# A routed layer's expert stage: fetched for in the stage before, its overflow blocks added in pairs

### What is the reference?

```python
def _L0_ffn_ref(x, Wg, W1, W2, W3, Ws1, Ws2, Ws3):      # D 512, H 256, E 32, TOP_K 4
    xf = x.reshape(T, D)                                 # T = 2048
    scores = jax.nn.softmax(xf @ Wg, axis=-1)
    weights, indices = jax.lax.top_k(scores, TOP_K)
    ...
    C = CAP_FACTOR * P // E                              # 1024 places for each expert
    y = jnp.zeros_like(xf)
    for e in range(E):
        pos = jnp.nonzero(pair_expert == e, size=C, fill_value=P)[0]
        ...
        xg = xf[tok]
        out = swiglu(xg, W1[e], W2[e], W3[e]) * w[:, None]
        y = y.at[tok].add(out)
    z = swiglu(xf, Ws1, Ws2, Ws3)
    return (y + z).reshape(B, S, D)
```

### Which lines change?

It has two parts. First, the pairs of the near blocks, the first two gathers and the first four experts' weights are fetched by the second stage's programs, into buffers that both stages share; in the last group the routing steps come ahead of a part of the shared expert's, and the table of far blocks is made between the first products of the third stage instead of ahead of them. Second, far blocks are taken in twos. A matrix `same` holds 1 where a row of the second block has the same token as a row of the first; the second block's rows, times that matrix, are added to the first block's in PSUM, and the second block's rows so merged get an index out of bounds, which its add skips. Both adds are then issued together. Far slots that hold no pair now also have an index out of bounds. The pair's weight is applied ahead of the down product. SyncE's step of the far loop fetches pairs after a wait for an earlier add than before, and then weights.

```diff
 # second stage, SyncE: last group, and after it
+                if not more:
+                    sp.wait_ge(v_done.sem, v_done.value(g, G))
+                    sp.wait_ge(qk_done.sem, qk_done.value(g, CQ))
+                    for v in range(RING):
+                        sp.dma_start(shared.w_raw[:, v, :], W_expert[v]).then_inc(shared.weights_landed[v], 16)
...
+            sp.wait_ge(scattered.sem, scattered.value(NG - 1, 16 * G * TOPK))
+            sp.dma_start(shared.near_pair[:].rearrange("p n two -> p (n two)"), pair_of_slot[0:FAR].rearrange("(p n) two -> p (n two)", p=P))\
+                .then_inc(shared.near_landed, 16)
 # second stage, GpSimd: far slots start out of bounds; two gathers at the end
-            nc.gpsimd.iota(empty_far[:, :, 0].rearrange("p (a n) -> p a n", a=2), pattern=[[0, 2], [1, P]], base=TOKENS, channel_multiplier=0)
+            nc.gpsimd.iota(empty_far[:, :, 0].rearrange("p (a n) -> p a n", a=2), pattern=[[0, 2], [1, P]], base=2 * ROWS_OUT, channel_multiplier=0)
...
+            pool.wait_ge(shared.near_landed, 16)
+            pool.nop(nofuse=True)
+            for j in range(EARLY):
+                pool.indirect_dma_start(shared.xg[:, j, :], None, normed_out, bass.IndirectOffsetOnAxis(ap=shared.near_pair[:, j, 0:1], axis=0))\
+                    .then_inc(shared.gathered[j], 16)
 # second stage, VectorE, last group
+                    choose(g)
+                    hidden_low(g, 0)
+                    place(g)
+                    shared_inner(g, 1)
+                    hidden_low(g, 1)
 # second stage, TensorE, last group
+                    shared_up(g, 2, 0, ks=range(KD // 2))
+                    rank_pairs(g)
+                    shared_up(g, 2, 0, ks=range(KD // 2, KD))
 # third stage, SyncE, far loop
-            def step(n, u, i):
-                fetch_weights(n + RING, u % RING)
-
-                sp.wait_ge(added, n * 16 + 16 * STATIC)
-                sp.nop(nofuse=True)
-                fetch_pair(n + ROWS - 1, (u + ROWS - 1) % ROWS)
+            def step(n, v, i):
+
+                sp.wait_ge(added, n * 16 + 16 * (STATIC + LEAD + 2 - FAR_ROWS))
+                sp.nop(nofuse=True)
+                fetch_pairs(n + LEAD, (v + LEAD) % FAR_ROWS)
+                fetch_weights(n + RING, v % RING)
+                fetch_weights(n + RING + 1, (v + 1) % RING)
+            def fetch_pairs(n, v):
                 rows = pair_of_slot[bass.ds(table_row(n), P), :]
-                sp.dma_start(far_pair[:, u, :], rows).then_inc(pair_landed[u], 16)
+                sp.dma_start(far_pair[:, v, :], rows).then_inc(pairs_landed[v // 2], 16)
+                sp.dma_start(first_pairs[:, v // 2, :], rows.rearrange("(one p) two -> one (p two)", one=1).to_broadcast([P, 2 * P]))\
+                    .then_inc(pairs_landed[v // 2], 16)
+                sp.dma_start(far_pair[:, v + 1, :], pair_of_slot[bass.ds(table_row(n + 1), P), :]).then_inc(pairs_landed[v // 2], 16)
 # third stage, GpSimd, far loop
-            def step(n, u, i):
-                a = (u + AHEAD) % ROWS
-                gather_far(n + AHEAD, a, i * 16 + 16 * ((u + AHEAD) // ROWS + 1))
-                add_far(n, u)
+            def step(n, v, i):
+                for k in (AHEAD, AHEAD + 1):
+                    gather_far(n + k, (v + k) % FAR_ROWS, i * 48 + 48 * ((v + k) // FAR_ROWS + 1))
+                pool.wait_ge(y_done.sem, y_done.value(n, STATIC + 2))
+                pool.wait_ge(match_steps.sem, match_steps.value(i * (FAR_ROWS // 2) + v // 2, 4))
+                pool.wait_ge(added, n * 16 + 16 * STATIC)
+                pool.nop(nofuse=True)
+                add_far(v % ROWS, far_pair[:, v, 0:1])
+                add_far((v + 1) % ROWS, second_to[:, v // 2:v // 2 + 1])
 # third stage, ScalarE, far loop
-                act.wait_ge(pair_landed[u], i * 16 + 16)
-                y_out(j, u, far_pair[:, u, 1:2].bitcast(F32), j * 16 + 16 * (2 - u % 2 - ROWS))
+                h_high(j + 1, (v + 1) % ROWS)
+                x_high(j + 4, (v + 4) % ROWS)
+
+                second_out(j + 1, (v + 1) % ROWS, j * 16 + 16 * (2 - ROWS))
+                w2_high(n + E + 2, (v + 2) % RING, j)
+                w13_high(n + E + 4, (v + 4) % RING, i * 64 + 16 * (E // RING + 1 + (v + 4) // RING), j + 2)
+                gate_of(j + 3, (v + 3) % ROWS)
+                first_out(i * (FAR_ROWS // 2) + v // 2, v % ROWS)
+                h_high(j + 2, (v + 2) % ROWS)
 # third stage, VectorE
+            def match(n, v, i):
+                p = i * (FAR_ROWS // 2) + v // 2
+                dve.wait_ge(pairs_landed[v // 2], i * 48 + 48)
+                V.tensor_copy(second_token[:], far_pair[:, v + 1, 0:1]).then_inc(match_steps.sem, 1)
+
+                dve.wait_ge(y_done.sem, y_done.value(n, STATIC - 2))
+                dve.wait_ge(match_steps.sem, match_steps.value(p, 1))
+                V.tensor_scalar(same[:, v // 2 % 2, :], first_pairs[:, v // 2, :].rearrange("q (p two) -> q p two", two=2)[:, :, 0],
+                                second_token[:], None, ALU.is_equal).then_inc(match_steps.sem, 1)
+                dve.wait_ge(match_steps.sem, match_steps.value(p, 2))
+                V.reduce_max(in_first[:], same[:, v // 2 % 2, :], AX.X).then_inc(match_steps.sem, 1)
+                dve.wait_ge(match_steps.sem, match_steps.value(p, 3))
+                dve.wait_ge(added, n * 16 + 16 * (STATIC + 2 - FAR_ROWS))
+                V.scalar_tensor_tensor(second_to[:, v // 2:v // 2 + 1], in_first[:], float(2 * ROWS_OUT), far_pair[:, v + 1, 0:1],
+                                       ALU.mult, ALU.add).then_inc(match_steps.sem, 1)
...
             grant(dve, xT_lo_done, h_steps, hT_lo_done)
+            w13_low(0, 0)
             x_low(0, 0)
-            w13_low(0, 0)
             x_low(1, 1)
             w2_low(0, 0)
+            dve.wait_ge(setup, 1)
+            count_blocks()
             x_low(2, 2)
             w13_low(1, 1)
             inner(0, 0)
+            place_blocks()
             h_low(0, 0)
             inner(1, 1)
+            write_table()
 # third stage, TensorE
+            def merge(j, v, p):
+                pe.wait_ge(match_steps.sem, match_steps.value(p, 2))
+                pe.wait_ge(y_done.sem, y_done.value(j, 1))
+                nc.tensor.matmul(down[0][:], same[:, v // 2 % 2, :], y[:, (v + 1) % ROWS, :], start=False, stop=True).then_inc(merged.sem, 1)
...
-            def step(n, u, i):
+            def step(n, v, i):
                 j = n + STATIC
-                turn_x(j + 3, (u + 3) % ROWS, i * 16 + 16 * (STATIC // ROWS + 1 + (u + 3) // ROWS))
-                go_up(j + 2, (u + 2) % ROWS, n + E + 2, (u + 2) % RING)
-                turn_h(j + 1, (u + 1) % ROWS)
-                go_down(j, u, n + E, u % RING)
+                turn_x(j + 3, (v + 3) % ROWS, i * 32 + 16 * (STATIC // ROWS + 1 + (v + 3) // ROWS))
+                go_up(j + 2, (v + 2) % ROWS, n + E + 2, (v + 2) % RING)
+                turn_h(j + 1, (v + 1) % ROWS)
+                go_down_far(j, n, v % ROWS, v % RING)
+                turn_x(j + 4, (v + 4) % ROWS, i * 32 + 16 * (STATIC // ROWS + 1 + (v + 4) // ROWS))
+                go_down_far(j + 1, n + 1, (v + 1) % ROWS, (v + 1) % RING)
+                go_up(j + 3, (v + 3) % ROWS, n + E + 3, (v + 3) % RING)
+                merge(j, v, i * (FAR_ROWS // 2) + v // 2)
+                turn_h(j + 2, (v + 2) % ROWS)
```

More of the change, by code:

```diff
@@ L13 @@
 from contextlib import ExitStack
+from dataclasses import dataclass
 import concourse.bass as bass
@@ L784 @@
 NG = B // G
+HE = 256
+KH = HE // P
+W13 = KD * 2 * HE
+W2 = KH * D
 TOKENS = B * P
@@ L801 @@
 ROWS = 2 * RING
-NBLOCKS = 56
-TURNS = NBLOCKS // ROWS
+EARLY = 2
+FAR_ROWS = 2 * ROWS
+NBLOCKS = 64
+TURNS = NBLOCKS // FAR_ROWS
 def self_attention_and_routing(nc, x1_in, W_qkT, W_vT, W_g, W_s13, W_s2, ident_in, before_in, normed_out, acc_out,
-                               pair_of_slot, expert_count):
+                               pair_of_slot, shared, W_expert):
     CQ = 2 * D // P
@@ L813, in self_attention_and_routing @@
         m = Memory(nc, stack, "sa")
+        wqk = [m.sb("wqk_hi", [P, KD, 2 * D], F32R), m.sb("wqk_lo", [P, KD, 2 * D], F32R)]
+        wv = [m.sb("wv_hi", [P, KD, D], F32R), m.sb("wv_lo", [P, KD, D], F32R)]
+        probs = m.sb("probs", [P, H, P])
+        probsT = m.sb("probsT", [P, H, P])
+        ident, before, expert_count = shared.ident, shared.before, shared.expert_count
         with nc.sbuf_tensor("sa_k_hi", [P, KD, G * P], F32R) as k_hi, nc.sbuf_tensor("sa_k_lo", [P, KD, G * P], F32R) as k_lo, \
@@ L879, in self_attention_and_routing @@
         empty_far = acc[:, 1, :].bitcast(I32).rearrange("p (n two) -> p n two", two=2)
-        empty_near = m.sb("empty_near", [P, STATIC, 2], I32)
+        empty_block = mixed[0:1, 0:2 * P].bitcast(I32).rearrange("p (n two) -> p n two", two=2)
+        empty_near = shared.near_pair
         SCALE = float(D) ** -0.5
@@ L985, in _ @@
```

(130 more changed lines are left out.)

101 lines of the change are left out of this document (54 added, 47 removed).

### What did one profiled run look like?

The page is one execution under the profiler, slowest core; times in us unless marked ns, Lnnn a source line. Parts: engine busy times, 40 slices in busy tenths (PEclk is TensorE's granted clock), DMA queues, the critical chain, the costliest instruction groups (busy, mean ns, idle before and its releaser), DMA issues. The chain is left out here.

```text
span 1652.9 us, 25718 instructions
## 1 busy us (share of the span) xinstructions
PE 1482.7 (90%) x7276; PEld 1203.7 (73%) x7276; DVE 1092.6 (66%) x1679; ACT 919.2 (56%) x1590; POOL 474.8 (29%) x400
## 2 busy tenths in 40 slices
PE   3899999999999999499999999998399999998674
PEld 2677777778778777378888888886287887877553
DVE  5788887887888885546546456264376777766654
ACT  5677677767777774244253262261265666666543
POOL 0111111112122110200220400403266666676442
PEclk9899999999999999699999999999599999999877
DMA  7767676666666663522021111110678999999776
GB/s 243 248 234 229 229 227 227 230 225 231 218 216 228 228 229 121 193 67 65 29 54 44 51 38 38 52 46 33 247 216 240 268 264 264 261 254 256 252 219 199
DMA packets 101759, 298.13 MB, mean 180 GB/s; under 512 B 16882, under 2 KB 34291, under 8 KB 94547
## 3 DMA queue, kind: packets, MB, share of 16 engines
q1 hardware_dynamic: 81714, 255.06, 45.4%
q0 software_dynamic: 20000, 42.55, 12.1%
HBM read 254.77 MB, written 34.41 MB: 175 GB/s over the span
## 5 line engine op out<-in xcount | busy, mean ns | idle before, releaser
L506 DVE TENSOR_TENSOR xa_ctx_lo<-xa_raw,xa_ctx_hi 128x1024 fp32r<-128x1024 f32 x256 | 338.3, 1347 | 58.6 <-ACT xa_ctx_hi L358 57.9
L358 ACT ACTIVATE xa_ctx_hi<-xa_raw 128x1024 fp32r<-128x1024 f32 x256 | 266.0, 1060 | 135.3 <-DMA xa_raw<-ctx_cols 60.6
L2052 DVE TENSOR_TENSOR ex_w_lo<-ex_w_raw,ex_w_hi 128x1024 fp32r<-128x1024 f32 (+1 forms) x96 | 169.6, 1769 | 77.9 <-ACT ex_w_hi L1923 76.4
L81 PE MATMUL ex_up<-ex_w_hi,ex_xT_hi 128*128 128x512 f32 x320 | 140.9, 440 | 31.0 <-DVE ex_w_lo L2052 28.5
L1872 POOL DMA_INDIRECT out<-ex_y,ex_near_pair x64 | 133.0, 2078 | 117.2 <-ACT ex_y L1957 66.0
L1923 ACT ACTIVATE ex_w_hi<-ex_w_raw 128x1024 fp32r<-128x1024 f32 (+1 forms) x96 | 143.2, 1496 | 35.6 <-DMA ex_w_raw<-W_expert 35.6
L308 POOL TENSOR_TENSOR xa_var_eps<-xa_mean_var,xa_eps_pow 128x1 f32<-128x1 f32 x16 | 3.0, 190 | 468.6 <-DVE xa_mean_var L525 468.6
L82 PE MATMUL ex_up<-ex_w_lo,ex_xT_hi 128*128 128x512 f32 x320 | 133.0, 416 | 0.0
L83 PE MATMUL ex_up<-ex_w_hi,ex_xT_lo 128*128 128x512 f32 x320 | 132.4, 414 | 0.0
L81 PE MATMUL xa_scores<-xa_ctx_hi,xa_cw_hi 128*128 128x512 f32 x256 | 102.6, 401 | 6.7 <-DVE xa_cw_lo L506 6.7
L81 PE MATMUL xa_summed<-xa_ctx_hi,xa_probsT_hi 128*128 128x512 f32 x256 | 106.8, 417 | 0.3
(11 more groups left out here) (303 smaller groups left out, 3797.0 us busy)
## 6 DMA issues: line engine op xcount, KB each, us to landing
ex_w_raw<-W_expert SPq DMA_DIRECT2D x50, 1536.0 KB, 8.6
xa_raw<-ctx_cols SPq DMA_DIRECT2D x128, 512.0 KB, 4.7
xa_raw<-ctx_rows SPq DMA_DIRECT2D x128, 512.0 KB, 4.5
out<-sa_acc SPq DMA_DIRECT2D x18, 256.0 KB, 2.0
xa_x_in<-x SPq DMA_DIRECT2D x16, 256.0 KB, 5.3
xa_raw<-W_lT SPq DMA_DIRECT2D x8, 512.0 KB, 4.3
x_rows<-xa_x SPq DMA_DIRECT2D x16, 256.0 KB, 5.2
normed_rows<-sa_xn_second SPq DMA_DIRECT2D x16, 256.0 KB, 2.0
```

Source lines behind the costliest of these rows:

```text
L81: nc.tensor.matmul(out, sh, mh, start=first, stop=False)
L358: return nc.scalar.activation(out, src, ACT.Copy)
L506: return V.tensor_tensor(out, raw, hi.bitcast(F32), ALU.subtract)
L2052: return V.tensor_tensor(out, raw, hi.bitcast(F32), ALU.subtract)
```

### What were the times without the change?

| what | value |
| --- | --- |
| time, median of 3 runs (lowest to highest) | 1646.14 us (1645.64 to 1650.95) |
| the profiled execution's own time, its span | 1655.06 us, 1652.9 us |
| PE, DVE, ACT, POOL busy, share of the span | 90%, 66%, 56%, 29% |
| DMA, mean rate | 180 GB/s |
| the chain that ended last: adds of near blocks, adds of far blocks, near gathers | 8%, 6%, 3% |

### What happened to the run time?

New time over old: 0.9837, so faster.

The changed kernel takes 1623.66 us as the median of 4 runs (1619.87 to 1629.13), against 1648.55 us for the kernel before beside it; the ratio is 0.9837, 95% interval 0.9805 to 0.987. It is some 25 us faster, and slower than the range forecast, whose upper end was 1619 us. The profiled execution took 1624.14 us, with a span of 1622.3 us.

What follows compares the result with a forecast made beforehand. Serial adds, with weight loads behind them, were taken to bound the far loop before, and DMA, 7.1 us a block less skipped rows, after. Sum: 1646 - 10 (start) - 32 (far loop) = 1604 us, range 1591 to 1619.

Steps and rivals of the forecast that it cites:

- the size of the far loop: Loop over the table's fourteen blocks in the third stage: 129 us would fall to 97 us, 32 us saved.
- the 2% that count as the same: Whole kernel: the outcome of an unchanged time, given a chance of 0.02, against faster 0.95 and slower 0.03.
- The start: Start of the third stage: first up product near 1172 instead of 1183.2 us, 11 us saved, 10 in the sum.
- the table's steps: Making the table between the third stage's first products was to cost 1 to 2 us of the 11 saved.
- The small steps: End of second stage: scatters some 3 us earlier, eaten again by pair load and two gathers; third stage still near 1166.
- serial adds: Far loop before: GpSimd waits 37.9 us for the add before, weight loads held behind adds; two adds together would end this.
- The size of a block: Far loop after: 6.9 us a block instead of 9.2, from the DMA share's 7.1 less skipped rows.
- the baseline of the far loop: Far loop before: fourteen blocks take 129 us, taken as 9.2 us each.
- Leaving unfilled rows out: Far loop: skipping unfilled rows was to lower the DMA share's 7.1 us a block; 6.9 was taken.

### Why the prediction found the two causes and missed the size of the far loop

The change makes the kernel faster by 25 us, 1648.55 to 1623.66, where 42 us, to 1604, had been forecast. By the ratio that is 1.6%, within the 2% that count as the same, an outcome that had been given a chance of 0.02. Two causes make it up, each run alone beside a kernel before of 1650.83 us: beginning the third stage inside the second gives 10.6 us (1640.18), and adding the far blocks in pairs, so that they no longer wait for each other one by one, gives 13.3 us (1637.49). The table has the stretches as differences of starts in the timelines, in us. Its fourth kernel is the one before with 16 places instead of 8 for the far blocks' pairs of token and weight, so that these are fetched further ahead and loads of weights no longer stand behind the last add; its adds stay one by one (1644.56 us, against 1650.97 beside it).

| stretch | before | only the start changed | only the far blocks paired | only 16 places | after |
| --- | --- | --- | --- | --- | --- |
| second stage's first instruction to first up product | 511.2 | 501.2 | 510.8 | 510.9 | 500.8 |
| first up product to last near add | 340.1 | 335.4 | 339.5 | 333.1 | 334.6 |
| last near add to the end | 129.6 | 125.2 | 110.0 | 122.0 | 109.6 |

The middle stretch has nearly the same work in all five and differs by up to 7 us, also between the kernel before and the one with 16 places, whose products and adds are the same there. So a single trace of before overstates the gain, and the medians are what counts.

**The start: right.** The forecast was that weights, pairs and two gathers fetched early leave only a high part, a low part and a turn ahead of the first up product, saving 11 us, less 1 to 2 for the table's steps between products. Alone it measured 10.6 us; what the table's steps cost can't be told in the middle stretch. The small steps hold too: the scatters begin 3.6 us earlier (462.8 us behind the second stage's first instruction, against 466.3), the load of pairs and the two gathers eat that again, and the stage itself begins 1.6 us later (495.5 against 493.9).

**What bounded the far loop: the adds, as forecast; the weights held behind them set no pace.** The forecast named serial adds, with weight loads held behind them, as ScalarE waited 35.6 us for weights. The chain of work that ended last, followed back through the far loop, shows which of the two set the pace. The lines are those of the kernel before (1531 to 1642 us), of the one with 16 places (1527 to 1632 us) and of the changed kernel (1526 to 1611 us); "issue" is time in which an engine waited for nothing that the profile shows, and SPq is SyncE's own program.

```profile
by line: DMA out<-ex_y,ex_far_pair 86.8%; issue 6.0%; DMA ex_far_pair<-pair_of_slot 3.2%; SPq L1815 2.6%; POOL out L1872 1.4%; POOLq L1801 0.4%; SPq L1819 0.3%; POOLq L1880 0.1%; POOLq L1893 0.1%; SPq L1842 0.1%; POOLq L1881 0.1%; POOLq L17
by line: DMA out<-ex_y,ex_far_pair 89.5%; issue 9.3%; POOLq L1802 0.5%; POOLq L1881 0.4%; POOLq L1883 0.3%; POOLq L1894 0.2%; POOLq L1882 0.1%
by line: issue 40.7%; ACT ex_w_hi L1988 19.4%; DVE ex_w_lo L2103 8.1%; DVE ex_hT_lo L2103 5.3%; PE ex_down L82 4.9%; DVE ex_h L2133 4.8%; DVE ex_xT_lo L2103 3.6%; PE ex_down L84 3.4%; PE ex_down L83 3.3%; DVE ex_half_weight L2130 2.1%; DVE 
```

Before, the adds' transfers are 87% of the chain, and no load of weights is named on it. With the 16 places ScalarE no longer waited for weights (39.2 us of its far loop when only the start was changed), but the block still took 8.1 us, against 8.2 in that loop, GpSimd's wait for the add before rose from 37.9 to 50.5 us, and 6.4 us were gained (3 to 10 by the interval) instead of 13.3. What left the chain there is the fetch of pairs: its load (3.2%) and SyncE's read of the table for it (L1815, 2.6%), together 6.4 us of 111. That is the size of the gain, but one trace of each does not show that it is the gain. The rest needs two adds in flight, which is what pairing and merging is for: with only the far blocks paired the loop falls to 7.0 us a block, and in the changed kernel's pairs no transfer, an add or a load, is on the chain. The Trainium skill (DMA: Bandwidth & Descriptors, Rules for kernel authors) says that an accumulating transfer reads its destination and writes it later, so that another add to the same bytes must wait for the first one's semaphore; no run here shows an add being lost, but that is the wait whose price the adds one by one show.

**The size of a block after the change: near in number, by luck in what was to bound it.** 6.9 us were forecast, 7.05 measured. The forecast took it from the DMA engines' 7.1 us a block, less the rows left out. Over the six spacings of pairs their share is 0.81, which is 5.7 us a block, and with the unfilled rows gathered and added again it is 0.92 in a loop just as long, 14.1 us a pair (1625.35 us in all), so they don't bound it. In the pairs' loop no engine but GpSimd waits for a transfer; VectorE is busy 67.6 of 84.6 us and waits 15.9 us for ScalarE's high parts, ScalarE 15.8 us for the second block's down product, and TensorE 10.2 us for low parts. That this chain of the three engines is the limit is read from these waits and from the chain above. No engine was made faster to prove it, and the adds are not far behind: ahead of two of the six later pairs GpSimd's last wait was for the second add of the pair before, 13.9 us in all.

**The step that failed: the baseline of the far loop.** The forecast divided a stretch of 129 us by 14 blocks and called 9.2 us the price of a block. That stretch (1516 to 1645 us) began ahead of the last near adds and ran to a few microseconds behind the last far add. The adds themselves stood 8.5 us apart in that trace and 8.2 us in the trace with only the start changed, which has the same loop. The trace was also one of an execution of 1655.06 us, while the sum began at the median of 1646. Then the whole 129 us was set against 14 blocks at 6.9 us, 97 us, with nothing for what a loop leaves at its ends. From the last near add to the end the pairs take 109.6 us: 13.5 us to the first pair, 84.5 us for six spacings, 2.3 us to the second add's issue and 9.3 us to run out. So the term was 13 us as the medians have it (15 to 20 us in single traces), not 32. With the measured 13 in its place the sum gives 1646 - 10 - 13 = 1623 us, so this term alone carries the miss.

**What did nothing.** Leaving unfilled rows out was counted towards the DMA's share; it moves 3.4 MB less and changes no time that can be told.

**What the deeper ring of pairs carries.** It looks like a detail of the pairing, and the gain hangs on the early fetch that it allows: with the pairs of token and weight fetched only after the add before, the paired kernel took 1652.39 us, slower by 28.7 us, since GpSimd stood 62.1 us before gathers without indices and its own adds stood behind them.

### What carries over to other kernels?

Take the price of an iteration from the spacing of one instruction that occurs once in each, never from a stretch divided by a count: filling and running out took 25 of the 110 us here and don't scale. When two waits of like size lie in one loop (adds 38 us, weights 36 us), follow the chain that ended last, or remove one wait alone: without the wait for weights a block still took 8.1 us. And where an in-order queue issues both the loads of one block and the stores of another, look at what its loads wait for before changing its stores.

### What was not expected of the hardware?

The adds of 256 KB took a median of 7.5 us from issue to landing in the far loop of the kernel before, while the DMA engines moved 246 GB/s in all. The Trainium skill (DMA: Bandwidth & Descriptors, Anatomy of one DMA) fits a transfer issued by GpSimd as 2.0 us and its bytes over 436 GB/s, an estimate of 2.6 us for these bytes; the measured 7.5 us decide, for a scatter that adds beside other traffic. In the changed kernel's far loop the first add of a pair landed in 5.7 us and the second, issued 2 us behind it, in 10.1 us (medians), so by estimate both were in some 12 us behind the first one's issue, against 8.2 to 8.5 us for each add one by one. A load of pairs of 1 KB landed in 1.7 us in the kernel before, in 6.1 us in the changed kernel's far loop, and in 7.2 us with 16 places for pairs alone, where it no longer waits for the last add and meets weight loads in flight; that these are the reason is likely, and no run isolates it. The distance at which it is fetched hides it.

TensorE's mean granted clock in the far loop was 0.83 before and 1.00 after, and the mean of an up product of high parts went from 522 to 404 ns. TensorE waited 27.0 us for low parts before and 10.2 us after in these stretches: the loop in which it waited less also had its products faster. What that gave to the time no run isolates.
